# Projection stage: value tiles and the next set's transposes placed between the query and key products

### What is the reference?

```python
xn = _ln(x, g1, b1)
q = _lin(xn, Wq, bq).reshape(b, n, H, HD) / np.sqrt(HD).astype(np.float32)
k = _lin(xn, Wk, bk).reshape(b, n, H, HD)
...
v = _lin(xn, Wv, bv).reshape(b, n, R, HD)
...
qv = _lin(xn, Wqv, bqv).reshape(b, n, H, 1, QK) / np.sqrt(QK).astype(np.float32)
qv = jnp.broadcast_to(qv, (b, n, H, R, QK))
comp = jnp.concatenate([qv, out], axis=-1) @ Ws.T + bs
```

### What was edited?

The order of the bank uses is changed. From the second set on, each query or key product is followed by one value tile of the set before, and products 3 to 6 of every set but the last are followed by one transpose of the next set. The last set's value tiles stand at the end. `x_t` gets a third slot, since three sets are now alive at once. The weight fold and the normalisation of the last tiles, which stood in one or two places on VectorE, are called after particular splits of the first three sets. TensorE walks the list of uses; ScalarE and VectorE follow the same order. The number of instructions of each kind stays as it was.

```diff
@@ -1498,12 +1498,16 @@
 
     T_USES, QK_USES, BANKS, TMPS = CHUNKS * KT, 2 * KT * CHUNKS, 8, 4
     LAST = BATCH - 1
+    T_AT, X_SLOTS = 3, 3
     uses = [("T", 0, u) for u in range(T_USES)]
     for b in range(BATCH):
-        uses += [("Q", b, n) for n in range(QK_USES)]
-        if b < LAST:
-            uses += [("T", b + 1, u) for u in range(T_USES)]
-        uses += [("V", b, t) for t in range(TILES)]
+        for n in range(QK_USES):
+            uses.append(("Q", b, n))
+            if b:
+                uses.append(("V", b - 1, n))
+            if b < LAST and 0 <= n - T_AT < T_USES:
+                uses.append(("T", b + 1, n - T_AT))
+    uses += [("V", LAST, t) for t in range(TILES)]
     number = {use: n for n, use in enumerate(uses)}
     with ExitStack() as ctx:
         room = Room(nc, ctx, "pj")
@@ -1578,7 +1582,7 @@
         stat = [sb(f"stat{n}", [P, TILES, 2]) for n in range(2)]
         rows = [sb(f"rows{n}", [P, TILES, DIM]) for n in range(2)]
         xt = sb("xt", [P, 2, CHUNK])
-        x_t = [room.pair(f"x_t{n}", [P, KT, SEQ]) for n in range(2)]
+        x_t = [room.pair(f"x_t{n}", [P, KT, SEQ]) for n in range(X_SLOTS)]
         qk_tmp = sb("qk_tmp", [P, TMPS, CHUNK])
         parts = [sb(f"parts{n}", [P, 2, KT, SPLITS, SEQ], BF16) for n in range(2)]
         banks = [room.ps(f"bank{n}", [P, 512]) for n in range(BANKS)]
@@ -1633,7 +1637,7 @@
                         sp.wait_ge(parts_ready, b * QK_USES + CHUNKS * (n + 1))
                         sp.dma_start(parts_d[which, b, :, m * P:(m + 1) * P, :].rearrange("s p n -> p s n"),
                                      parts[b % 2][:, which, m]).then_inc(parts_stored[b % 2], 16)
-                    if b == 0:
+                    if b == 1:
                         sp.wait_ge(h7_ready, 1)
                         sp.dma_start(rows_of(h_d)[LAST, :, CT:TILES], h7[:]).then_inc(h7_stored, 16)
                 sp.wait_ge(h7_stored, 16)
@@ -1684,70 +1688,73 @@
                     else:
                         pe.wait_ge(values_ready, b * TILES + n + 1)
 
-                def turn(b):
-                    for u in range(T_USES):
-                        c, k = divmod(u, KT)
-                        free("T", b, u)
-                        past(pe, rows_ready, (b - 1) * TILES + CT * (c + 1))
-                        for t in range(CT):
-                            mm = pe.transpose(bank("T", b, u)[:, t * P:(t + 1) * P],
-                                              rows_at(b)[:, c * CT + t, k * P:(k + 1) * P], ident[:])
-                        mm.then_inc(full, 1)
+                def turn(b, u):
+                    c, k = divmod(u, KT)
+                    past(pe, rows_ready, (b - 1) * TILES + CT * (c + 1))
+                    for t in range(CT):
+                        mm = pe.transpose(bank("T", b, u)[:, t * P:(t + 1) * P],
+                                          rows_at(b)[:, c * CT + t, k * P:(k + 1) * P], ident[:])
+                    mm.then_inc(full, 1)
+
+                def query_or_key(b, n):
+                    which, m, c = n // (KT * CHUNKS), n // CHUNKS % KT, n % CHUNKS
+                    pe.wait_ge(x_t_ready, b * T_USES + KT * (c + 1))
+                    for k in range(KT):
+                        mm = product3(pe, bank("Q", b, n)[:],
+                                      cut((w_q, w_k)[which], slice(None), k, slice(m * P, (m + 1) * P)),
+                                      cut(x_t[b % X_SLOTS], slice(None), k, slice(c * CHUNK, (c + 1) * CHUNK)),
+                                      k == 0, k == KT - 1)
+                    mm.then_inc(full, 1)
+
+                def value(b, t):
+                    if b == 0 and t == 0:
+                        pe.wait_ge(folded, 1)
+                    for k in range(KT):
+                        mm = product3(pe, bank("V", b, t)[:, 0:V_WIDTH],
+                                      cut(x_t[b % X_SLOTS], slice(None), k, slice(t * P, (t + 1) * P)),
+                                      cut(w_v, slice(None), k), k == 0, k == KT - 1)
+                    mm.then_inc(full, 1)
 
                 loading.wait_identity(pe)
-                turn(0)
-                loading.wait_weights(pe)
-                for b in range(BATCH):
-                    for n in range(QK_USES):
-                        which, m, c = n // (KT * CHUNKS), n // CHUNKS % KT, n % CHUNKS
-                        free("Q", b, n)
-                        pe.wait_ge(x_t_ready, b * T_USES + KT * (c + 1))
-                        for k in range(KT):
-                            mm = product3(pe, bank("Q", b, n)[:],
-                                          cut((w_q, w_k)[which], slice(None), k, slice(m * P, (m + 1) * P)),
-                                          cut(x_t[b % 2], slice(None), k, slice(c * CHUNK, (c + 1) * CHUNK)),
-                                          k == 0, k == KT - 1)
-                        mm.then_inc(full, 1)
-                    if b < LAST:
-                        turn(b + 1)
-                    pe.wait_ge(folded, 1)
-                    for t in range(TILES):
-                        free("V", b, t)
-                        for k in range(KT):
-                            mm = product3(pe, bank("V", b, t)[:, 0:V_WIDTH],
-                                          cut(x_t[b % 2], slice(None), k, slice(t * P, (t + 1) * P)),
-                                          cut(w_v, slice(None), k), k == 0, k == KT - 1)
-                        mm.then_inc(full, 1)
+                for n, (kind, b, step) in enumerate(uses):
+                    if n == T_USES:
+                        loading.wait_weights(pe)
+                    free(kind, b, step)
+                    {"T": turn, "Q": query_or_key, "V": value}[kind](b, step)
 
             @block.scalar
             def _(act):
                 loading.scalar(act)
 
-                def turned(b):
-                    for u in range(T_USES):
-                        c, k = divmod(u, KT)
-                        wait_full(act, "T", b, u)
-                        past(act, x_t_ready, b * T_USES + u - 1)
-                        for out in (xt[:, u % 2], x_t[b % 2][0][:, k, c * CHUNK:(c + 1) * CHUNK]):
-                            ins = act.activation(out, bank("T", b, u)[:], ACT.Identity,
-                                                 bias=cols[:, 1, k:k + 1], scale=cols[:, 0, k:k + 1])
-                        ins.then_inc(xt_ready, 1)
-
-                turned(0)
+                def turned(b, u):
+                    c, k = divmod(u, KT)
+                    wait_full(act, "T", b, u)
+                    past(act, x_t_ready, b * T_USES + u - 1)
+                    for out in (xt[:, u % 2], x_t[b % X_SLOTS][0][:, k, c * CHUNK:(c + 1) * CHUNK]):
+                        ins = act.activation(out, bank("T", b, u)[:], ACT.Identity,
+                                             bias=cols[:, 1, k:k + 1], scale=cols[:, 0, k:k + 1])
+                    ins.then_inc(xt_ready, 1)
+
+                def biased(b, n):
+                    which, m, c = n // (KT * CHUNKS), n // CHUNKS % KT, n % CHUNKS
+                    if n == 0:
+                        past(act, parts_stored[b % 2], 16 * 2 * KT * (b // 2))
+                    wait_full(act, "Q", b, n)
+                    past(act, parts_ready, b * QK_USES + n - TMPS + 1)
+                    bias = cols[:, 3, m:m + 1] if which else q_bias[:, m:m + 1]
+                    for out in (qk_tmp[:, n % TMPS], parts[b % 2][:, which, m, 0, c * CHUNK:(c + 1) * CHUNK]):
+                        ins = act.activation(out, bank("Q", b, n)[:], ACT.Identity, bias=bias,
+                                             scale=1.0 if which else float(HEAD_DIM) ** -0.5)
+                    ins.then_inc(part_ready, 1)
+
+                for u in range(T_USES):
+                    turned(0, u)
                 act.wait_ge(fold_step, 4)
                 for b in range(BATCH):
-                    past(act, parts_stored[b % 2], 16 * 2 * KT * (b // 2))
                     for n in range(QK_USES):
-                        which, m, c = n // (KT * CHUNKS), n // CHUNKS % KT, n % CHUNKS
-                        wait_full(act, "Q", b, n)
-                        past(act, parts_ready, b * QK_USES + n - TMPS + 1)
-                        bias = cols[:, 3, m:m + 1] if which else q_bias[:, m:m + 1]
-                        for out in (qk_tmp[:, n % TMPS], parts[b % 2][:, which, m, 0, c * CHUNK:(c + 1) * CHUNK]):
-                            ins = act.activation(out, bank("Q", b, n)[:], ACT.Identity, bias=bias,
-                                                 scale=1.0 if which else float(HEAD_DIM) ** -0.5)
-                        ins.then_inc(part_ready, 1)
-                    if b < LAST:
-                        turned(b + 1)
+                        biased(b, n)
+                        if b < LAST and 0 <= n - T_AT < T_USES:
+                            turned(b + 1, n - T_AT)
 
             @block.vector
```

(49 more changed lines are left out.)

### What does the profiler show before the change?

One profiled execution on the slowest core, in us unless ns is written; L12 is line 12 of the kernel. 1 busy time (PEld: TensorE's weight loads), 2 busy tenths in 40 slices (PEclk: granted clock), 3 DMA queues, 4 the chain that ended last, 5 costly groups with the idle time before them and its releaser, 6 DMA issues. The chain is left out here.

```text
span 3310.1 us, 54718 instructions
## 1 busy us (share of the span) xinstructions
PE 3079.5 (93%) x18342; PEld 2539.0 (77%) x18342; DVE 2255.0 (68%) x4905; ACT 1304.3 (39%) x1844; POOL 830.0 (25%) x822
## 2 busy tenths in 40 slices
PE   3998897999999999997799999999999999997996
PEld 2777775787787788776488888888888888887885
DVE  4776656877677777768766666666666666663785
ACT  1444333332232232225344444444444444442664
POOL 0111110000000000003034444444444434444344
PEclk6999998999999999997799999999999999998998
DMA  3001005423233233344200000000000000001110
GB/s 122 20 20 38 26 7 147 137 90 94 82 98 92 91 98 86 97 120 154 79 21 18 16 19 19 19 19 16 18 19 19 19 16 17 20 11 58 34 50 26
DMA packets 144698, 178.03 MB, mean 54 GB/s; under 512 B 33050, under 2 KB 87198, under 8 KB 144552
## 3 DMA queue, kind: packets, MB, share of 16 engines
q1 hardware_dynamic: 143832, 175.77, 18.2%
q10 hardware_dynamic: 720, 0.40, 0.1%
HBM read 145.54 MB, written 30.54 MB: 53 GB/s over the span
## 5 line engine op out<-in xcount | busy, mean ns | idle before, releaser
L2058 PEld LDWEIGHTS at_out<-ai_values,at_prob 128*128 128x128 f32 x8192 | 1000.5, 192 | 75.2 <-issue 2.6
L2058 PE MATMUL at_out<-ai_values,at_prob 128*128 (+1 forms) x8192 | 1015.3, 276 | 0.0
L2124 DVE TENSOR_REDUCE at_half_max<-at_max 128x1 f32<-128x512 f32 x1024 | 659.1, 685 | 393.8 <-PE at_max L2023 388.1
L2102 ACT ACTIVATE at_prob<-at_score 128x1024 f32<-128x1024 f32 x512 | 523.6, 1023 | 704.4 <-PE at_score L2033 702.6
L1187 ACT ACTIVATE moe_hidden<-moe_hidden,moe_b 128x512 f32<-128x512 f32 x320 | 219.5, 688 | 647.4 <-PE moe_hidden L128 555.1
L2023 PE MATMUL at_max<-ai_k_stacks,ai_q_stacks 96*128 96x512 bf16 x1024 | 325.6, 387 | 21.9 <-DVE at_half_max L2124 10.5
L2033 PE MATMUL at_score<-ai_q_stacks,ai_k_stacks 120*128 120x512 bf16 x1024 | 307.4, 381 | 0.6 <-ACT at_prob L2102 0.6
L1990 POOL TENSOR_TENSOR at_product<-at_mixed,at_weight 128x1024 f32<-128x1024 f32 x64 | 123.0, 1922 | 714.2 <-DVE at_weight L2180 714.2
L1399 DVE TENSOR_TENSOR moe_hidden<-moe_hidden,moe_spread 128x512 f32<-128x512 f32 x256 | 176.8, 691 | 136.9 <-ACT moe_hidden L1187 127.4
L126 PE MATMUL moe_hidden<-moe_x_t_hi,moe_w_hi 128*128 128x512 f32 x640 | 256.8, 401 | 11.2 <-ACT moe_hidden L1187 6.4
L126 PE MATMUL moe_y<-moe_scaled_hi,moe_w_hi 128*128 128x512 f32 x640 | 254.8, 398 | 4.5 <-DVE moe_scaled_lo L1405 4.5
(11 more groups left out here) (393 smaller groups left out, 5025.0 us busy)
## 6 DMA issues: line engine op xcount, KB each, us to landing
moe_spread<-expert_weights_dram SPq DMA_DIRECT2D x512, 128.0 KB, 3.0
parts_dram<-pj_parts SPq DMA_DIRECT2D x16, 768.0 KB, 3.5
ai_q_stacks<-parts_dram SPq DMA_DIRECT2D x384, 32.0 KB, 1.7
ai_k_stacks<-parts_dram SPq DMA_DIRECT2D x384, 32.0 KB, 1.8
pi_x<-x_ga_dram SPq DMA_DIRECT2D x16, 512.0 KB, 3.9
pi_staging<-in_moe_w_dram SPq DMA_DIRECT2D x16, 512.0 KB, 4.4
ga_x_ln<-in_x_dram SPq DMA_DIRECT2D x4, 1024.0 KB, 5.9
ga_x_res<-in_x_dram SPq DMA_DIRECT2D x4, 1024.0 KB, 5.7
```

Source lines behind the costliest of these rows:

```text
L2058: mm = pe.matmul(bank[:, place:place + V_USED], prob[head.half][:, j, t * P:(t + 1) * P], values[:, b * TILES + j, 0:V_USED], start=(j == ...
L2102: act.activation(prob[scoring.half][:, t], score_ps[t % 2][:], ACT.Exp).then_inc(prob_ready, 1)
L2124: vec.tensor_reduce(half_max[:, t, half:half + 1], max_ps[half][:], X_AXIS, ALU.max).then_inc(max_read, 1)
```

### How fast was the old version?

| of before | value |
|---|---|
| median of three executions | 3308.27 us |
| profiled execution, device time | 3311.94 us |
| its span | 3310.1 us |
| TensorE busy in the span | 3079.5 us (93%) |
| VectorE busy in the span | 2255.0 us (68%) |
| ScalarE busy in the span | 1304.3 us (39%) |
| stretch of the projection stage | about 1480 to 1594 us |
| TensorE busy in that stretch | 90.49 us of 114 |
| VectorE busy in that stretch | 91.53 us of 114 |
| ScalarE busy in that stretch | 63.47 us of 114 |
| granted TensorE clock in that stretch | 0.79 of full |

### What did the forecast say?

The prediction took VectorE to bind the stage, TensorE close behind. Of 13.7 us of boundary waits nearly all should go; minus 4 us for low-clock steps, about 10 us less, 3298.3 us, range 3293.5 to 3305 us.

### Faster or slower?

Change in run time: -0.34%.

| | before | after |
|---|---|---|
| median | 3308.27 us (3304.43 to 3312.63, 7 runs) | 3298.24 us (3295.72 to 3299.54, 7 runs) |
| profiled span | 3310.1 us | 3295.4 us |
| first VectorE instruction of the stage to its last value (A) | 1480.84 to 1594.39 us: 113.6 us | 1479.58 to 1582.06 us: 102.5 us |
| first split to last value (B) | 1490.15 to 1594.39 us: 104.2 us | 1488.90 to 1582.06 us: 93.2 us |

The ratio of the times is 0.9966 with a 95% interval of 0.9956 to 0.9976: the kernel is 10.0 us faster. In the profiled executions the stage accounts for 11.1 us; 1.3 us more lie ahead of it, where nothing was changed, and 2.4 us behind it. These last two are of the size by which executions of one kernel differ, so what follows is read from the stage. (B) leaves out the loads and the first transposes at the start.

What follows compares the result with a forecast made beforehand.

Steps and rivals of the forecast that it cites:

- drained queues: At each boundary between two sets, VectorE and TensorE were said to drain; VectorE's waits there came to 13.7 us.
- VectorE binds, TensorE close behind: In the stage, VectorE was taken as the bound; TensorE, about 18 us a set, hides behind it only at full clock.
- The per-set estimate: VectorE's work per set: eight splits of 1.79 us, 1.8 us of values, 2.6 us of low halves, about 19 us.
- the sum, made from waits: Over the stage: 13.7 us of boundary waits minus 4 us gives about 10 us less, 3298.3 us.
- The charge of 4 us: Taken off the gain: 2 us for TensorE's low-clock start after the fold, about 2 us for later dips.
- The later fold and spread norms cost nothing more: In the first three sets, moving fold and norms adds no time; their 12 us or so stay on VectorE.
- The way to the slower side: In the mixed order the clock stays near 0.51 to 0.74, TensorE needs 25 us or more a set; near 3316 us; slower 0.05.

### Why was the prediction right, and where its steps missed?

**The main cause.** Before, each of the three boundaries between sets made VectorE, the engine that binds the stage, wait: 4.9 us in all inside the transposes, and 8.8 us in all for the first query result of the next set (2.80, 2.85 and 3.19 us). These waits came to 13.7 us. With the change, VectorE has splits to do while value tiles and transposes are made, and value tiles to empty while the first product of the next set is made. The waits are then 1.87 us, and 0.36 us at the end of the stage are new. The difference, 11.5 us, is what the stage lost (113.6 to 102.5 us, 11.1 us) but for 0.4 us; about that much is in the four instructions that normalise the last tiles, 521 ns each in the mean against 408 ns, and smaller differences in the other instructions cancel. The kernel went from 3308.27 to 3298.24 us, and the prediction was 3298.3 us.

**Part of the old waits was the clock.** The prediction took the waits as drained queues alone. Before, TensorE came out of each boundary at the low clock. Here is the first query product of the third set, its first matmul and the first matmul behind the product, in the kernel before and with the transposes moved alone (start us, duration us):

```profile
1550.01 0.80 PE L126 MATMUL pj_bank<-pj_x_t_hi,pj_w_q_hi 128*128 128x512 f32 x1 [0.45 <-DVE ai_values L1839]
...
1552.74 0.63 PE L126 MATMUL pj_bank<-pj_x_t_hi,pj_w_q_hi 128*128 128x512 f32 x1
```

```profile
1544.98 0.50 PE L126 MATMUL pj_bank<-pj_x_t_hi,pj_w_q_hi 128*128 128x512 f32 x1 [2.25 <-DVE ai_values L1813]
...
1546.48 0.40 PE L126 MATMUL pj_bank<-pj_x_t_hi,pj_w_q_hi 128*128 128x512 f32 x1
```

Both start 0.36 us behind VectorE's first value instruction, and the product takes 2.73 us at the low clock and 1.50 us at the high one. VectorE's wait for its result is 2.85 us in the one and 1.59 us in the other, less by the same 1.2 to 1.3 us. At all three boundaries before, the product ran at the low clock (2.72, 2.73 and 2.65 us), so some 3.6 us of the 13.7 us, by this estimate, came through the clock. The high clock is not what removed the waits, though. With 5.3 us of work added to VectorE the clock did fall early in the third set (the row gives the stretch, its length, busy us and instructions of TensorE, its weight loads, VectorE, ScalarE and GpSimd, then the granted clock and DMA),

```profile
1539.50:1544.50 5.00, 4.97 (x15) 4.22 (x16) 4.83 (x12) 1.27 (x2) 2.51 (x3) 0.50 0.46 170
```

and with 5.3 us added to TensorE too (0.51 from 1540.6 to 1543.9 us); VectorE shows no wait there in either, since it had results of the set before to work on.

**Both moves are needed.** With the transposes moved alone the stage took 109.3 us, with the value tiles moved alone 109.5 us, with both moved and all else in its old place 101.3 us. Alone they save 8.3 us in sum, together 12.3 us; from the first split to the last value, which leaves out a start that was 0.8 us shorter in the first two, it is 3.5 and 3.2 us alone and 12.3 us together. With one kind of work left at the boundary, VectorE still runs dry there: with the transposes moved alone it waited 3.64, 1.59 and 1.83 us for the first query results of the three later sets, with the value tiles moved alone 1.62 us inside each set's transposes, and TensorE waited 24.9 us for low halves.

**VectorE binds, TensorE close behind.** That step held. From 1521 us to the last values VectorE shows no wait with the change, while TensorE waits 2.56, 1.25 and 1.54 us for VectorE. Loads added to each say the same, with less certainty: 5.3 us more for VectorE lengthened the stretch from first split to last value by 3.8 us, 5.3 us more for TensorE by 2.1 us, each in one execution. In the medians of the whole kernel, each against the kernel before beside it, the loads took back 1.7 and 0.1 us of the gain. In the last set the two are level: a step takes 2.01 us on VectorE, and TensorE takes 2.05 us for a product and a tile. Per set the prediction gave VectorE about 19 us; the third set took 21.3 us (first split 1542.27 to 1563.56 us), with 1.1 us of norms and with splits lengthened to as much as 2.4 us. The per-set estimate was too low; the sum, made from waits, did not use it.

**The charge of 4 us was mis-sized.** The prediction took 2 us for TensorE's start at the low clock after the fold, at about 4 us a step; a step there took 3.84 us, and VectorE's wait measured 1.87 us. It took 2 us more for later dips of the clock. There were none: the clock is 1.00 from 1523 to 1582 us, and the only later wait is 0.36 us. The stage by itself therefore gained 11.1 us, not 10. The forecast's own sum, 13.7 minus 4, is 9.7 us and was rounded to 10; unrounded it gives 3298.6 us. That the median lies within 0.1 us of the forecast is in good part luck: the charge was 1.8 us too high, the unchanged parts of the kernel differed by 1.3 us ahead of the stage and 2.4 us behind it between the two profiled executions, and the times of the changed kernel lie between 3295.72 and 3299.54 us.

**"The later fold and spread norms cost nothing more" was wrong.** With fold and norms left in their old places the stage is 1.2 us shorter, in one execution of each. There, the norms stand right behind the fold and cover TensorE's restart; spread out, they leave VectorE 1.87 us without work.

**The way to the slower side did not come.** It needed a clock of 0.51 to 0.74 throughout the mixed order. TensorE did wait there, 2.56 us at the start of the third set, and its clock held. With a load added to either engine it did fall at this place, to 0.50 and 0.51, and was back at 1.00 from 1546 us on, with TensorE at work without a pause. TensorE's timeline after, at the low clock and then at the high one (start us, duration us):

```profile
1518.08 0.63 PE L126 MATMUL pj_bank<-pj_x_t_hi,pj_w_q_hi 128*128 128x512 f32 x1
1518.51 0.63 PE L127 MATMUL pj_bank<-pj_x_t_lo,pj_w_q_hi 128*128 128x512 f32 x1
...
1523.77 0.40 PE L128 MATMUL pj_bank<-pj_x_t_hi,pj_w_q_lo 128*128 128x512 f32 x1
1524.01 0.40 PE L126 MATMUL pj_bank<-pj_x_t_hi,pj_w_q_hi 128*128 128x512 f32 x1
```

A matmul of a query product starts 0.43 us behind the one before it at 1518 us, and 0.24 us behind it at 1524 us. The Trainium skill, page "TensorE: Matmul & The Clock Gate", section "What's actually happening", says that the clock has two levels, 1.2 and 2.4 GHz; by that, the trace agrees: the rows differ by a factor of 1.8, the granted clock reads 0.50 from 1517 to 1520 us and 1.00 from 1523 us on.

### What carries over to other kernels?

At a boundary between repeated pieces, add up the waits of the engine that binds the stage: here that sum, 13.7 us, was within 3 us of what the overlap won, 11.1 us, with work brought there from both sides. Look at all the kinds of work that end at the boundary at once; moving one of two gave about a third of the gain or less of moving both. Ask also at which clock TensorE leaves the boundary, as it was part of these waits. And where an engine must start up again behind a long wait, it is worth trying to leave independent work of the binding engine right there: here that was 1.2 us better than spreading it out, in one execution of each.

### What did the runs show of the hardware?

The clock held through a pause. TensorE's timeline after, around the start of the third set:

```profile
1537.24 0.28 PE L128 MATMUL pj_bank<-pj_w_v_hi,pj_x_t_lo 128*128 128x146 f32 x1
1540.08 0.47 PE L126 MATMUL pj_bank<-pj_x_t_hi,pj_w_q_hi 128*128 128x512 f32 x1 [2.56 <-DVE pj_x_t_lo L1810]
```

It stood still for 2.56 us, and the next product ran at the high clock; the windows on both sides show 1.00. The length of the pause alone does not tell. The clock also held through pauses of 1.54 us here and 2.25 us with the transposes moved alone. It was low right behind pauses of 2.43 us (third boundary, kernel before), 3.90 us (load on VectorE) and 1.80 us (load on TensorE):

```profile
1538.57 0.28 PE L128 MATMUL pj_bank<-pj_w_v_hi,pj_x_t_lo 128*128 128x146 f32 x1
1540.64 0.74 PE L126 MATMUL pj_bank<-pj_x_t_hi,pj_w_q_hi 128*128 128x512 f32 x1 [1.80 <-DVE pj_x_t_lo L1814]
```

No run tested what makes the difference.

VectorE's split takes longer while GpSimd works. Two splits of the timeline after, the cast and the last subtraction of each, and the first subtraction of the second:

```profile
1537.81 0.43 DVE L1825 CAST pj_parts<-pj_qk_tmp 128x512 bf16<-128x512 f32 x1
1538.27 0.69 DVE L1827 TENSOR_TENSOR pj_parts<-pj_qk_tmp,pj_parts 128x512 bf16<-128x512 f32 x1
...
1539.86 0.68 DVE L1823 TENSOR_TENSOR pj_qk_tmp<-pj_qk_tmp,pj_parts 128x512 f32<-128x512 f32 x1
1540.57 0.60 DVE L1825 CAST pj_parts<-pj_qk_tmp 128x512 bf16<-128x512 f32 x1
1541.20 0.92 DVE L1827 TENSOR_TENSOR pj_parts<-pj_qk_tmp,pj_parts 128x512 bf16<-128x512 f32 x1
```

and GpSimd in the same stretch, making normalised rows:

```profile
1538.65 3.91 POOL L1662 TENSOR_SCALAR pj_rows<-pj_h,pj_stat 128x256 f32<-128x256 f32 x4
```

The cast went from 0.43 to 0.60 us and the last subtraction from 0.69 to 0.92 us; the first subtraction kept its 0.68 us. Over the whole stage after the change all 23 casts outside GpSimd's work took 0.43 us, and the seven that overlap its rows 0.51 to 0.82 us. The Trainium skill, page "GPSIMD Engine Reference", section "Key points", says that GpSimd shares its SBUF interfaces with VectorE and that they contend when VectorE reads two inputs from SBUF or runs in a two-port mode. By that, the trace agrees in part: the last subtraction, of two inputs from SBUF, is longer where the two overlap, and the first, which has two as well, is not in this split. No run took GpSimd's work away to show it alone.
